# Target attention on one core: which batches a round holds, and where in memory its loads find them

**Trace summary.** One profiled execution on the slowest core, in us unless ns is written; L12 is line 12 of the kernel. 1 busy time (PEld: TensorE's weight loads), 2 busy tenths in 40 slices (PEclk: granted clock), 3 DMA queues, 4 the chain that ended last, 5 costly groups with the idle time before them and its releaser, 6 DMA issues.

```text
span 510.9 us, 16841 instructions
## 1 busy us (share of the span) xinstructions
PE 326.1 (64%) x7251; PEld 299.0 (59%) x7251; DVE 434.4 (85%) x310; ACT 73.1 (14%) x311; POOL 309.2 (61%) x167
## 2 busy tenths in 40 slices
PE   1936559485666758577495655757576395755756
PEld 0836559385655747477384645757466384654645
DVE  0899999988888988888988889988889888889781
ACT  2221111110111110111110111110111110111101
POOL 3476755755755755755755756756656656656553
PEclk9966665665655656555665655657576665766669
DMA  8999999999999999999999999999999999999994
GB/s 326 395 424 424 426 421 424 426 427 428 426 428 426 428 426 428 427 427 426 428 423 430 428 426 427 426 428 425 430 426 428 427 424 430 427 427 423 425 423 166
DMA packets 23649, 212.72 MB, mean 416 GB/s; under 512 B 4688, under 2 KB 6864, under 8 KB 7376
## 3 DMA queue, kind: packets, MB, share of 16 engines
q1 hardware_dynamic: 21024, 211.77, 98.4%
q10 hardware_dynamic: 2608, 0.69, 0.6%
HBM read 211.93 MB, written 0.52 MB: 416 GB/s over the span
## 4 chain that ended last, share of the span: by engine, by line
DMA 54%; DVE 26%; issue 9%; POOL 6%; PE 4%; ACT 1%; SPq 0%; ACTq 0%; DVEq 0%; POOLq 0%
DMA key<-in_r_item_keys 52%; DVE dots L262 13%; DVE key L257 11%; POOL spread L195 4%; PE cross L477 3%; POOL key L185 2%; DMA wi_sb<-in_L_rec_W_item 2%; PE mixed_ps L486 0%; DVE scores L272 0%; DVE peak L277 0%; DVE peak_t L280 0%; DVE batch_peak L282 0%; PE query L413 0%; ACT target_t L313 0%; PE cross L422 0%
## 5 line engine op out<-in xcount | busy, mean ns | idle before, releaser
L477 PE MATMUL cross<-value,spread 128*32 128x64 f32 x6400 | 184.3, 304 | 149.3 <-issue 89.2
L477 PEld LDWEIGHTS cross<-value,spread 128*32 128x32 f32 x6400 | 169.5, 167 | 155.4 <-issue 154.9
L262 DVE TENSOR_REDUCE dots<-key 128x50 f32<-128x3200 f32 x64 | 223.1, 3486 | 2.2
L257 DVE TENSOR_TENSOR key<-key,query 128x2432 f32<-128x2432 f32 x64 | 171.8, 2685 | 55.3 <-DMA key<-in_r_item_keys 41.2
L185 POOL TENSOR_TENSOR key<-key,query_sb 128x768 f32<-128x768 f32 x64 | 116.3, 1818 | 168.2 <-DMA key<-in_r_item_keys 159.2
L195 POOL TENSOR_TENSOR spread<-weights,own 128x1600 f32<-128x1600 f32 x63 | 183.0, 2905 | 25.5 <-ACT weights L357 25.5
L433 PE MATMUL mask_ps<-mask_f,place 128*128 128x50 f32 x512 | 69.0, 298 | 2.8 <-issue 1.7
L433 PEld LDWEIGHTS mask_ps<-mask_f,place 128*128 128x128 f32 x512 | 66.7, 214 | 5.7 <-issue 5.7
L383 ACT COPY crossed<-cross 128x64 f32<-128x64 f32 x64 | 13.6, 212 | 314.0 <-PE cross L477 314.0
L413 PE MATMUL query<-w_query,target_rep 64*128 64x64 f32 x128 | 34.4, 421 | 4.9 <-ACT target_rep L318 3.0
L413 PEld LDWEIGHTS query<-w_query,target_rep 64*128 64x128 f32 x128 | 28.8, 312 | 10.8 <-issue 9.0
(11 more groups left out here) (33 smaller groups left out, 76.1 us busy)
## 6 DMA issues: line engine op xcount, KB each, us to landing
key<-in_r_item_keys SPq DMA_DIRECT2D x64, 1600.0 KB, 24.3
value<-in_r_item_values SPq DMA_DIRECT2D x63, 1600.0 KB, 27.4
mask_raw<-in_r_mask SPq DMA_DIRECT2D x1, 1500.0 KB, 18.1
value<-in_r_item_values SPq DMA_DIRECT2D x1, 768.0 KB, 14.1
out<-out_sb ACTq DMA_DIRECT2D x16, 32.0 KB, 7.8
value<-in_r_item_values SPq DMA_DIRECT2D x1, 512.0 KB, 14.9
target_sb<-in_r_target_key SPq DMA_DIRECT2D x1, 384.0 KB, 11.7
value<-in_r_item_values SPq DMA_DIRECT2D x1, 320.0 KB, 15.3
```

The source lines that it names most:

```text
L257: nc.vector.tensor_tensor(key_sb[j][:, PI:, :], key_sb[j][:, PI:, :], q.unsqueeze(1).to_broadcast([P, LI - PI, D]), ALU.mult).then_inc(mul ...
L262: nc.vector.tensor_reduce(out=dots[:, k, h * LI:(h + 1) * LI], in_=key_sb[j][:, :, :], axis=AX.X, op=ALU.add).then_inc(summed, 1)
L477: last = nc.tensor.matmul(cross[j % 2][q:q + TB, 0:D], spread[:, j, i, :], value_sb[j][:, i * D:(i + 1) * D], start=(i < COLS), stop=(i >= ...
```

**Old kernel.**

| | us |
|---|---|
| median of 3 runs | 513.35 (512.57 to 513.53) |
| the profiled execution | 512.68 |
| its span, from the first instruction to the last | 510.9 |
| VectorE busy | 434.4 (85%) |
| TensorE busy | 326.1 (64%) |
| GpSimd busy | 309.2 (61%) |
| ScalarE busy | 73.1 (14%) |

**Reference program.**

```
scaler = jnp.float32(D) ** 0.5
q = target_key @ W_target.T
k = jnp.einsum('bld,ed->ble', item_keys, W_item)
v = jnp.einsum('bld,ed->ble', item_values, W_value)
scores = jnp.einsum('bd,bld->bl', q, k) / scaler
scores = scores + -100000000.0 * (1.0 - mask.astype(scores.dtype))
w = jax.nn.softmax(scores, axis=1)
return jnp.einsum('bl,bld->bd', w, v)
```

**Change tried.** Round r now holds batches 16q + r, for q from 0 to 127. The three views of the inputs that depend on this, and that of the output, change:

- The mask of the 15 later rounds is, for a partition, one run of 12,000 bytes, where it was 15 runs of 800 bytes. Round 0's mask is 128 runs of 800 bytes either way.
- A tile of keys or of values is 32 batches that lie 16 x 51,200 = 819,200 bytes (800 KiB) apart. Each batch is still one run of 51,200 bytes over four partitions of 12,800.
- A partition's 16 targets lie one behind the other, so that both target loads have the runs they had (1,024 and 3,072 bytes), each now 4,096 bytes from the next, and the copy into `target_t` writes its 512 columns in order.
- The 128 output rows of a round, 256 bytes each, go to places 4,096 bytes apart instead of side by side.

SyncE also adds 1 to a semaphore, `values_asked`, between the wait for a value buffer and the value load. Nothing waits for that semaphore.

```
-    keys_v = keys.rearrange("b (o i) d -> (b o) (i d)", o=PARTS).rearrange("(c p) x -> c p x", p=P)
-    values_v = values.rearrange("b (o i) d -> (b o) (i d)", o=PARTS).rearrange("(c p) x -> c p x", p=P)
-    mask_v = mask.rearrange("(r b) x -> b r x", b=P)
+    keys_v = keys.rearrange("(q r) (o i) d -> r q o (i d)", r=ROUNDS, o=PARTS)
+    values_v = values.rearrange("(q r) (o i) d -> r q o (i d)", r=ROUNDS, o=PARTS)
+    mask_v = mask.rearrange("(q r) x -> q r x", r=ROUNDS)
...
-    target_head = target[0:P * HEAD, :].rearrange("(p x) d -> p x d", x=HEAD)
-    target_rest = target[P * HEAD:, :].rearrange("(p x) d -> p x d", x=REST)
-    out_v = out.rearrange("(r b) d -> r b d", b=P)
+    target_v = target.rearrange("(q r) d -> q r d", r=ROUNDS)
+    out_v = out.rearrange("(q r) d -> r q d", r=ROUNDS)
...
+            def batches(rows, r, j):
+                return rows[r, j * TB:(j + 1) * TB, :, :]
...
-                sp.dma_start(key_sb[j][:, :, :].rearrange("p i d -> p (i d)"),
-                             keys_v[RT * r + j]).then_inc(keys_in[j], 16)
+                sp.dma_start(key_sb[j][:, :, :].rearrange("p i d -> p (i d)"), batches(keys_v, r, j)).then_inc(keys_in[j], 16)
...
                         sp.wait_ge(cross_ready, RT * (r - 1) + j + 1)
+
+                        sp.sem_inc(values_asked, 1)
...
-                        sp.dma_start(value_sb[j][:, :], values_v[RT * r + j]).then_inc(values_in[j], 16)
+                        sp.dma_start(value_sb[j][:, :], batches(values_v, r, j)).then_inc(values_in[j], 16)
...
-                if n == 0:
-                    rows = target_t[:, 0:P * HEAD].rearrange("d (p x) -> d x p", x=HEAD)
-                else:
-                    rows = target_t[:, P * HEAD:].rearrange("d (p x) -> d x p", x=REST)[:, HEAD * (n - 1):HEAD * n, :]
-                nc.scalar.copy(rows, cross[n % 2][0:D, :].rearrange("d (x p) -> d x p", x=HEAD)).then_inc(target_copied, 1)
+                nc.scalar.copy(target_t[:, P * HEAD * n:P * HEAD * (n + 1)], cross[n % 2][0:D, :]).then_inc(target_copied, 1)
```

More of the change, by code:

```diff
@@ L33, in target_attention @@
     assert COLS * TB == P and RT * TB == P and RT * LI <= 512 and ROUNDS * P == B
-    keys_v = keys.rearrange("b (o i) d -> (b o) (i d)", o=PARTS).rearrange("(c p) x -> c p x", p=P)
-    values_v = values.rearrange("b (o i) d -> (b o) (i d)", o=PARTS).rearrange("(c p) x -> c p x", p=P)
-    mask_v = mask.rearrange("(r b) x -> b r x", b=P)
+    keys_v = keys.rearrange("(q r) (o i) d -> r q o (i d)", r=ROUNDS, o=PARTS)
+    values_v = values.rearrange("(q r) (o i) d -> r q o (i d)", r=ROUNDS, o=PARTS)
+    mask_v = mask.rearrange("(q r) x -> q r x", r=ROUNDS)
     HEAD = 4
-    REST = ROUNDS - HEAD
-    target_head = target[0:P * HEAD, :].rearrange("(p x) d -> p x d", x=HEAD)
-    target_rest = target[P * HEAD:, :].rearrange("(p x) d -> p x d", x=REST)
-    out_v = out.rearrange("(r b) d -> r b d", b=P)
+    target_v = target.rearrange("(q r) d -> q r d", r=ROUNDS)
+    out_v = out.rearrange("(q r) d -> r q d", r=ROUNDS)
     ctx = ExitStack()
@@ L94, in target_attention @@
         keys_in = [sem(f"keys_in{j}") for j in range(RT)]
+        values_asked = sem("values_asked")
         values_in = [sem(f"values_in{j}") for j in range(RT)]
@@ L153, in body @@
                             sp.dma_start(value_sb[j][:, i0 * D:i1 * D],
-                                         values_v[RT * r + j, :, i0 * D:i1 * D]).then_inc(pieces_in[n], 16)
+                                         batches(values_v, r, j)[:, :, i0 * D:i1 * D]).then_inc(pieces_in[n], 16)
                     else:
-                        sp.dma_start(value_sb[j][:, :], values_v[RT * r + j]).then_inc(values_in[j], 16)
+                        sp.dma_start(value_sb[j][:, :], batches(values_v, r, j)).then_inc(values_in[j], 16)
             load_keys(0, 0, True)
@@ L160, in _ @@
             load_keys(0, 1, True)
-            sp.dma_start(target_sb[:, HEAD:, :], target_rest).then_inc(target_rest_in, 16)
+            sp.dma_start(target_sb[:, HEAD:, :], target_v[:, HEAD:, :]).then_inc(target_rest_in, 16)
             sp.dma_start(wv_sb[:, :], w_value).then_inc(wv_in, 16)
@@ L300, in _ @@
         def _(act):
-            act.dma_start(target_sb[:, 0:HEAD, :], target_head).then_inc(target_in, 16)
+            act.dma_start(target_sb[:, 0:HEAD, :], target_v[:, 0:HEAD, :]).then_inc(target_in, 16)
             act.dma_start(wt_sb[:, :], w_target).then_inc(weights_in, 16)
```

**Outcome.** About level: a run takes 0.34% less time than it did.

The changed kernel took **511.72 us** in the median of 7 executions (511.45 to 512.27), the kernel before 513.59 in the same 7 rounds (512.57 to 513.88). The ratio is 0.9966, with a 95% interval of 0.9955 to 0.9978: faster by 0.34%, some 1.7 us. The forecast was 512.4 us, a gain of 0.18%. So the sign and the range hold, the gain is nearly twice what the sum gave, and of the three outcomes the one with 36% came, not the one with 48%.

The account below looks back on a forecast made before the run. The prediction took the DMA stream, always busy at 427 GB/s, plus a short tail to bound the kernel. The mask's 0.9 us, all other terms 0, from the median 513.35 gave 512.4 us; range 511.6 to 513.1.

Parts of the forecast that it names:

- The mask, 0.9 us (0.8 to 1.0): Mask load near the start: 1,920 short runs become 128 long ones, which saves 0.9 us of DMA time.
- It reaches the end: DMA queue from start to end: it never runs dry, so the 0.9 us saved stand at the last landing.
- order on SyncE: First loads on SyncE: the fourth key load's issue falls from 12.79 to about 0.4 us, which gives no time.
- the step: Semaphore instruction on SyncE ahead of 60 value loads: between nothing and 0.33 us each, covered by waits, so 0.
- the third dimension: Issue of the three-dimensional loads on SyncE: up to double as long, covered by the queue, so 0.
- Keys and values: Key and value loads, 98% of the bytes: runs spread 800 KiB apart cost the same per packet, so 0.
- the engines' lag: End of the loads: the slowest engine sets the end and may swallow the mask's gain, 513.3 us; chance 10%.
- The rival of a faster stream: Key and value stream: spread reads run slightly faster, 428 GB/s, 511.3 us with the mask; chance 6%.
- The tail: After the last bytes: 5.2 us of products, one scaling and one store, which the change leaves as they are.
- One of the prediction's own signs of being wrong: End of the run: a tail from the last bytes that is longer than 5.2 us would show the forecast wrong.
- a cost per jump: Key and value loads: spread runs cost a start each, +2.1 - 0.9 = +1.2 us, 514.6 us; chance 8%.
- a loss from the pitch: Key and value stream: equal distances slow it; at 421 GB/s +6.1 us, 519.5 us; chance 8%.

Follow-up runs that it names:

- the mask alone: The kernel before with only the mask's view changed, so that a partition's 16 mask rows are one run: 511.96 us, ratio 0.9974.
- the runs 2 MiB apart: The changed kernel with each tile of keys and values read as 32 runs of 51,200 bytes exactly 2 MiB apart: 514.92 us, ratio 1.0019.
- the busy tail: The kernel before with 14 small products that nothing reads added on TensorE in the last round: 514.03 us, ratio 1.0021.

**Why the prediction was right and where it missed.**

- **What bounds the kernel**: right. 427 GB/s in the middle, before and after, and 1.0 us less of stream at the start moves the last round by 0.93 us when it is alone.
- **The mask, 0.9 us (0.8 to 1.0)**: 1.0 measured in the stream, 0.93 at tile 60 with the mask alone. Mis-sized by a tenth of a microsecond at most.
- **It reaches the end; order on SyncE; the step; the third dimension**: as forecast. The queue did not run dry, the 12 us of issue gave nothing by themselves, the step is not measurable, and loads that take 0.54 us to issue instead of 0.33 cost nothing that shows.
- **Keys and values, "I take 0: the rate that rows 2 show is that of engines that are always busy at a time nearly proportional to bytes"**: this is the step that missed. The rate is a mean over 16 engines, and it did stay. But the kernel waits for the last engine of each load, and with the layout that one came 0.6 us sooner at tile 60. The prediction used the engines' lag only against a gain. The rival of a faster stream had the sign (6%), but not the mechanism: no rate of 428 appears.
- **The tail**: the 5.2 us "which the change leaves as they are" are 5.1 in both profiles, as forecast. What was misread is their start: the last 82 products do not start "when the slowest has brought its share". Before, they start at 505.74, while the last piece of the last load is complete at 506.27; after, at 504.80 and 504.44. Tile 60 starts 1.83 us sooner in the pair of profiles and the last tile 1.98 (502.57 against 504.55), but the pause inside that tile grew by 1.06 us and gave back half. One of the prediction's own signs of being wrong came with it: from the last bytes to the span's end it is 5.5 us, over the 5.2 named (4.6 before).
- **The rivals on the slower side**: neither a cost per jump nor a loss from the pitch appears at 800 KiB.

Together: at tile 60, 0.9 from the mask and 0.6 from engines that finish closer. At the end the pair of profiles and the fastest executions (511.45 against 512.42) show 1.0, which is the mask's part; the sum had 0.9. The medians show 1.6 to 1.9; the rest goes along with fewer long executions, and no run shows why. So that the result lies within 511.6 to 513.1, near its lower end, is in part luck: no term of the sum stood for this second part.

**What to carry to other kernels.**

In a kernel that its loads bound, price a change of layout by packets (here an estimated 8.4 ns each beside the bytes) and by the slowest of the DMA engines, not by the mean rate alone: a rate that stays the same can hide engines that finish over 4 us apart, and every wait on a load is a wait for the last of them. Long runs (51,200 bytes) can be spread far apart, up to 800 KiB here, to make a small tensor's rows contiguous. And where less than a percent decides, look at the clock and the pauses of the last microseconds, and at the scatter of the executions, before believing one pair of profiles: what is gained early need not reach the end.

**What the runs showed of the hardware that was not expected.**

The last tile stops after nine of its items in each profile of before and of the changed kernel (and in those of the experiments but two, the runs 2 MiB apart and the busy tail), where the program has no wait for values (its pieces begin at items 0, 24 and 40). About then the DMA queue that the profile calls "instruction" moves one packet of 16 KB. Its row in the changed kernel, from 502 to 503 us (packets, MB, share of the engines):

```profile
q8 instruction: 1, 0.02, 6.9%
```

In the trace the packet ends at 503.54, and before at 504.56. The products go on 1.3 and 1.2 us later, at 504.80 and 505.74, and 1.2 to 1.4 us after that packet in the ten other profiles that have the stop. That TensorE waits there for its own instructions is what these rows suggest; no run takes the pause away. If it is so, the end of this kernel is no longer set by its data alone: in the changed kernel the last bytes have landed before TensorE goes on.
